# The place of ScalarE's table load for exp and ln in a token-tower kernel, with longer explicit instruction orders

## What was changed

`reloads` names `keep`, the first operation of `a_wkv2`, where it named `rise0`, the first of `a_wkv1`. The condition under which `a_wkv3` loads by hand now looks at the steps from `a_wkv2` on. The lists of PE, ACT, DVE and POOL are laid out anew; the steps in them are the same. Below are the function and, of the lists, the steady stretch around one chunk.

```diff
 def reloads(ch):
     order = places("act")
-    a, b = order.index(("a_wkv1", ch.base)), order.index(("a_wkv3", ch.base))
-    return ["rise0"] + ["log"] * any(step in ("a_r", "b_gate", "c_up0", "c_up1") for step, _ in order[a:b])
+    a, b = order.index(("a_wkv2", ch.base)), order.index(("a_wkv3", ch.base))
+    return ["keep"] + ["log"] * any(step in ("a_r", "b_gate", "c_up0", "c_up1") for step, _ in order[a:b])
...
     "pe": """
-        c_down.5 c_up1.6 a_r.9 b_key0.8 a_turn0.10 c_turn0.6 a_turn1.10 a_emb.10 b_key1.8 b_key2.8 b_key3.8
+        c_down.5 c_up1.6 a_r.9 b_key0.8 b_key1.8 c_turn0.6 a_turn0.10 a_turn1.10 b_key2.8 a_emb.10 b_key3.8
         b_gate.8 b_value.8 c_cols.7 a_cols.10 b_out.9 c_up0.7 a_k.10 c_turn1.6 a_v.10 b_cols.9 c_down.6 c_up1.7
...
     "act": """
-        c_cols.6 a_y.9 a_cols.9 a_part.9 c_up0.6 b_norm.8 a_k.9 a_v.9 c_sq0.6 c_turn1.5 b_cols.8 b_part.8
-        a_wkv1.9 c_up1.6 b_high.8 a_wkv2.9 a_r.9 a_turn0.10 c_sq1.6 a_turn1.10 c_turn0.6 b_key0.8 c_norm.7
-        a_emb.10 b_key1.8 b_key2.8 b_key3.8 b_gate.8 c_sqn.7 a_wkv3.9 a_norm.10 c_cols.7 a_y.10 a_cols.10
+        a_cols.9 a_part.9 a_y.9 c_up0.6 b_norm.8 a_k.9 c_turn1.5 a_v.9 c_sq0.6 b_cols.8 b_part.8 c_norm.7
+        a_wkv1.9 c_up1.6 b_high.8 a_wkv2.9 a_r.9 c_sq1.6 b_key0.8 a_turn0.10 a_turn1.10 b_key1.8 b_key2.8
+        a_emb.10 b_key3.8 c_turn0.6 c_sqn.7 a_wkv3.9 b_gate.8 a_norm.10 c_cols.7 a_cols.10 a_part.10 a_y.10
...
     "dve": """
-        c_norm.7 a_wkv4.9 b_value.8 c_split.7 b_x1.9 a_mix.10 c_stat.8 c_up0.7 c_quant0.7 a_wkv1.10 c_down.6
+        c_norm.7 a_wkv4.9 b_value.8 c_split.7 c_stat.8 b_x1.9 a_mix.10 c_up0.7 c_quant0.7 a_wkv1.10 c_down.6
```

More of the change, by code:

```diff
@@ L66 @@
     "pe": """
[L67 to L71, removed]
@@ L72 @@
-        b_key2.2 b_key3.2 b_gate.2 b_value.2 c_cols.1 a_cols.4 b_out.3 c_up0.1 a_k.4 c_turn1.0 a_v.4 b_cols.3
-        c_down.0 c_up1.1 a_r.4 b_key0.3 a_turn0.5 c_turn0.1 a_turn1.5 a_emb.5 b_key1.3 b_key2.3 b_key3.3
+        w_par.0 a_turn0.0 a_turn1.0 a_emb.0 a_cols.0 a_k.0 a_v.0 w_turn0.0 a_r.0 a_turn0.1 a_turn1.1 a_emb.1
+        a_cols.1 b_out.0 a_k.1 w_turn1.0 a_v.1 a_r.1 b_cols.0 a_turn0.2 a_turn1.2 a_emb.2 b_key0.0 b_key1.0
+        b_key2.0 b_key3.0 b_gate.0 b_value.0 w_turn2.0 a_cols.2 b_out.1 a_k.2 a_v.2 b_cols.1 a_r.2 a_turn0.3
@@ L74 @@
+        a_turn1.3 c_cols.0 a_emb.3 b_key0.1 b_key1.1 b_key2.1 b_key3.1 b_gate.1 c_up0.0 b_value.1 b_out.2
+        a_cols.3 a_k.3 b_cols.2 a_v.3 c_up1.0 a_r.3 b_key0.2 b_key1.2 c_turn0.0 b_key2.2 b_key3.2 a_turn0.4
+        a_turn1.4 b_gate.2 a_emb.4 b_value.2 c_cols.1 b_out.3 a_cols.4 c_up0.1 a_k.4 a_v.4 b_cols.3 c_turn1.0
+        c_down.0 c_up1.1 a_r.4 b_key0.3 b_key1.3 c_turn0.1 a_turn0.5 a_turn1.5 b_key2.3 a_emb.5 b_key3.3
         b_gate.3 b_value.3 c_cols.2 a_cols.5 b_out.4 c_up0.2 a_k.5 c_turn1.1 a_v.5 b_cols.4 c_down.1 c_up1.2
-        a_r.5 b_key0.4 a_turn0.6 c_turn0.2 a_turn1.6 a_emb.6 b_key1.4 b_key2.4 b_key3.4 b_gate.4 b_value.4
+        a_r.5 b_key0.4 b_key1.4 c_turn0.2 a_turn0.6 a_turn1.6 b_key2.4 a_emb.6 b_key3.4 b_gate.4 b_value.4
@@ L76 @@
         c_cols.3 a_cols.6 b_out.5 c_up0.3 a_k.6 c_turn1.2 a_v.6 b_cols.5 c_down.2 c_up1.3 a_r.6 b_key0.5
[L77 to L80, removed]
@@ L81 @@
-        b_key2.7 b_key3.7 b_gate.7 b_value.7 c_cols.6 a_cols.9 b_out.8 c_up0.6 a_k.9 c_turn1.5 a_v.9 b_cols.8
-        c_down.5 c_up1.6 a_r.9 b_key0.8 a_turn0.10 c_turn0.6 a_turn1.10 a_emb.10 b_key1.8 b_key2.8 b_key3.8
+        b_key1.5 c_turn0.3 a_turn0.7 a_turn1.7 b_key2.5 a_emb.7 b_key3.5 b_gate.5 b_value.5 c_cols.4 a_cols.7
+        b_out.6 c_up0.4 a_k.7 c_turn1.3 a_v.7 b_cols.6 c_down.3 c_up1.4 a_r.7 b_key0.6 b_key1.6 c_turn0.4
+        a_turn0.8 a_turn1.8 b_key2.6 a_emb.8 b_key3.6 b_gate.6 b_value.6 c_cols.5 a_cols.8 b_out.7 c_up0.5 a_k.8
@@ L83 @@
+        c_turn1.4 a_v.8 b_cols.7 c_down.4 c_up1.5 a_r.8 b_key0.7 b_key1.7 c_turn0.5 a_turn0.9 a_turn1.9 b_key2.7
+        a_emb.9 b_key3.7 b_gate.7 b_value.7 c_cols.6 a_cols.9 b_out.8 c_up0.6 a_k.9 c_turn1.5 a_v.9 b_cols.8
+        c_down.5 c_up1.6 a_r.9 b_key0.8 b_key1.8 c_turn0.6 a_turn0.10 a_turn1.10 b_key2.8 a_emb.10 b_key3.8
         b_gate.8 b_value.8 c_cols.7 a_cols.10 b_out.9 c_up0.7 a_k.10 c_turn1.6 a_v.10 b_cols.9 c_down.6 c_up1.7
-        a_r.10 b_key0.9 a_turn0.11 c_turn0.7 a_turn1.11 a_emb.11 b_key1.9 b_key2.9 b_key3.9 b_gate.9 b_value.9
+        a_r.10 b_key0.9 b_key1.9 c_turn0.7 a_turn0.11 a_turn1.11 b_key2.9 a_emb.11 b_key3.9 b_gate.9 b_value.9
@@ L85 @@
         c_cols.8 a_cols.11 b_out.10 c_up0.8 a_k.11 c_turn1.7 a_v.11 b_cols.10 c_down.7 c_up1.8 a_r.11 b_key0.10
[L86 to L94, removed]
@@ L95 @@
-        c_down.12 b_cols.15 c_up1.13 c_turn0.13 b_key0.15 b_key1.15 b_key2.15 b_key3.15 b_gate.15 b_value.15
-        c_cols.14 c_up0.14 c_turn1.13 c_down.13 c_up1.14 c_turn0.14 c_cols.15 c_up0.15 c_turn1.14 c_down.14
-        c_up1.15 c_turn0.15 c_turn1.15 c_down.15
+        b_key1.10 c_turn0.8 a_turn0.12 a_turn1.12 b_key2.10 a_emb.12 b_key3.10 b_gate.10 b_value.10 c_cols.9
+        a_cols.12 b_out.11 c_up0.9 a_k.12 c_turn1.8 a_v.12 b_cols.11 c_down.8 c_up1.9 a_r.12 b_key0.11 b_key1.11
+        c_turn0.9 a_turn0.13 a_turn1.13 b_key2.11 a_emb.13 b_key3.11 b_gate.11 b_value.11 c_cols.10 a_cols.13
@@ new lines @@
+        b_out.12 c_up0.10 a_k.13 c_turn1.9 a_v.13 b_cols.12 c_down.9 c_up1.10 a_r.13 b_key0.12 b_key1.12
+        c_turn0.10 a_turn0.14 a_turn1.14 b_key2.12 a_emb.14 b_key3.12 b_gate.12 b_value.12 c_cols.11 a_cols.14
+        b_out.13 c_up0.11 a_k.14 c_turn1.10 a_v.14 b_cols.13 c_down.10 c_up1.11 a_r.14 b_key0.13 b_key1.13
+        c_turn0.11 a_turn0.15 a_turn1.15 b_key2.13 a_emb.15 b_key3.13 b_gate.13 b_value.13 c_cols.12 a_cols.15
+        b_out.14 c_up0.12 a_k.15 c_turn1.11 a_v.15 b_cols.14 c_down.11 c_up1.12 b_key0.14 b_key1.14 c_turn0.12
@@ L98 @@
+        a_r.15 b_key2.14 b_key3.14 b_gate.14 b_value.14 c_cols.13 b_out.15 c_up0.13 c_turn1.12 c_down.12
+        b_cols.15 c_up1.13 b_key0.15 b_key1.15 c_turn0.13 b_key2.15 b_key3.15 b_gate.15 b_value.15 c_cols.14
+        c_up0.14 c_turn1.13 c_down.13 c_up1.14 c_turn0.14 c_cols.15 c_up0.15 c_turn1.14 c_down.14 c_up1.15
+        c_turn0.15 c_turn1.15 c_down.15
         """,
     "act": """
-        a_turn0.0 w_par.0 a_turn1.0 a_emb.0 a_norm.0 w_sq0.0 a_y.0 a_cols.0 a_part.0 w_sq1.0 w_key.0 a_k.0 a_v.0
@@ L101 @@
[L101 to L120, removed]
@@ L121 @@
-        c_turn0.5 b_key0.7 c_norm.6 a_emb.9 b_key1.7 b_key2.7 b_key3.7 b_gate.7 c_sqn.6 a_wkv3.8 a_norm.9
-        c_cols.6 a_y.9 a_cols.9 a_part.9 c_up0.6 b_norm.8 a_k.9 a_v.9 c_sq0.6 c_turn1.5 b_cols.8 b_part.8
-        a_wkv1.9 c_up1.6 b_high.8 a_wkv2.9 a_r.9 a_turn0.10 c_sq1.6 a_turn1.10 c_turn0.6 b_key0.8 c_norm.7
-        a_emb.10 b_key1.8 b_key2.8 b_key3.8 b_gate.8 c_sqn.7 a_wkv3.9 a_norm.10 c_cols.7 a_y.10 a_cols.10
-        a_part.10 c_up0.7 b_norm.9 a_k.10 a_v.10 c_sq0.7 c_turn1.6 b_cols.9 b_part.9 a_wkv1.10 c_up1.7 b_high.9
@@ L126 @@
[L126 to L135, removed]
@@ L136 @@
-        c_sqn.11 a_wkv3.13 a_norm.14 c_cols.11 a_y.14 a_cols.14 a_part.14 c_up0.11 b_norm.13 a_k.14 c_turn1.10
-        a_v.14 c_sq0.11 b_cols.13 b_part.13 a_wkv1.14 c_up1.11 b_high.13 a_wkv2.14 a_r.14 a_turn0.15 c_sq1.11
-        a_turn1.15 c_turn0.11 b_key0.13 c_norm.12 a_emb.15 b_key1.13 b_key2.13 b_key3.13 b_gate.13 c_sqn.12
-        a_wkv3.14 a_norm.15 c_cols.12 a_y.15 a_cols.15 a_part.15 c_up0.12 b_norm.14 a_k.15 c_turn1.11 a_v.15
-        b_cols.14 b_part.14 a_wkv1.15 c_sq0.12 a_wkv2.15 c_up1.12 c_norm.13 c_turn0.12 b_high.14 a_r.15
@@ L141 @@
-        b_key0.14 b_key1.14 c_sq1.12 b_key2.14 b_key3.14 b_gate.14 c_sqn.13 a_wkv3.15 c_cols.13 c_up0.13
-        b_norm.15 c_turn1.12 c_norm.14 c_sq0.13 b_cols.15 b_part.15 b_high.15 c_up1.13 c_turn0.13 b_key0.15
-        c_sq1.13 b_key1.15 b_key2.15 b_key3.15 b_gate.15 c_sqn.14 c_cols.14 c_up0.14 c_turn1.13 c_norm.15
-        c_sq0.14 c_up1.14 c_turn0.14 c_sq1.14 c_sqn.15 c_cols.15 c_up0.15 c_turn1.14 c_sq0.15 c_up1.15
-        c_turn0.15 c_sq1.15 c_turn1.15
+        w_par.0 a_turn0.0 a_turn1.0 a_emb.0 a_norm.0 w_sq0.0 a_y.0 a_cols.0 a_part.0 w_sq1.0 w_key.0 a_k.0 a_v.0
@@ new lines @@
+        w_turn0.0 a_wkv1.0 a_r.0 a_turn0.1 a_wkv2.0 a_turn1.1 w_sq2.0 w_sq3.0 a_emb.1 a_wkv3.0 a_norm.1 a_y.1
+        a_cols.1 a_part.1 a_k.1 w_turn1.0 a_wkv1.1 b_norm.0 a_v.1 a_wkv2.1 a_r.1 b_cols.0 a_turn0.2 b_part.0
+        a_turn1.2 b_high.0 w_sq4.0 w_sq5.0 a_wkv3.1 a_emb.2 b_key0.0 b_key1.0 b_key2.0 b_key3.0 a_norm.2
+        b_gate.0 a_y.2 w_turn2.0 a_cols.2 a_part.2 c_norm.0 b_norm.1 a_k.2 c_sqn.0 a_v.2 b_cols.1 b_part.1
+        b_high.1 a_r.2 a_turn0.3 a_turn1.3 a_wkv1.2 a_wkv2.2 a_emb.3 b_key0.1 b_key1.1 b_key2.1 c_cols.0
@@ new lines @@
+        b_key3.1 a_wkv3.2 b_gate.1 c_up0.0 a_y.3 a_norm.3 c_sq0.0 a_cols.3 a_part.3 b_norm.2 a_k.3 b_cols.2
+        b_part.2 a_v.3 a_wkv1.3 b_high.2 c_up1.0 a_wkv2.3 b_key0.2 c_sq1.0 b_key1.2 a_r.3 b_key2.2 a_turn0.4
```

(47 more changed lines are left out.)

50 lines of the change are left out of this document (30 added, 20 removed).

## What the kernel has to compute

```python
x: ids (16, 256);  D = 256, FF = 1024, INTER = 704
h = w0[ids] @ w1 * (ids != 0) * 16                      # E = 512 -> 256
a = layer_norm(layernorm(h), ln1)                       # part a
k, v = mixed(a, mix_k) @ wk, mixed(a, mix_v) @ wv       # mixed: each row with the row before it
r = sigmoid(mixed(a, mix_r) @ wr)
wkv = wkv_scan(k, v, time_decay, time_first)            # exponentials of running maxima, one division
x = layernorm(h) + (r * wkv) @ wo                       # part b
b = layer_norm(x, ln2)
kk = square(relu(mixed(b, cmix_k) @ cwk))
h = h + x + sigmoid(mixed(b, cmix_r) @ cwr) * (kk @ cwv)
n = layernorm(h)                                        # part c
g = silu(fp4(n) @ fp4(w_gate)) * (fp4(n) @ fp4(w_up))
out = h + fp4(g) @ fp4(w_down)                          # fp4: quantise and dequantise in blocks of 16
```

## Baseline

| | |
|---|---|
| median of 3 runs | 812.15 us (809.74 to 812.64) |
| the profiled execution: its time, its span | 811.32 us, 809.5 us |
| TensorE (PE) busy | 706.7 us, 87% |
| VectorE (DVE) busy | 628.4 us, 78% |
| ScalarE (ACT) busy | 601.2 us, 74% |
| GpSimd (POOL) busy | 163.9 us, 20% |
| chain of waits, by engine | PE 50%, ACT 20%, DVE 20%, issue 8% |

### Profiler output for the unedited kernel

One profiled execution on the slowest core, in us unless ns is written; L12 is line 12 of the kernel. 1 busy time (PEld: TensorE's weight loads), 2 busy tenths in 40 slices (PEclk: granted clock), 3 DMA queues, 4 the chain that ended last, 5 costly groups with the idle time before them and its releaser, 6 DMA issues.

```text
span 809.5 us, 11541 instructions
## 1 busy us (share of the span) xinstructions
PE 706.7 (87%) x3877; PEld 628.5 (78%) x3877; DVE 628.4 (78%) x1112; ACT 601.2 (74%) x1001; POOL 163.9 (20%) x336
## 2 busy tenths in 40 slices
...
GB/s 163 192 2 26 1 27 0 27 1 40 1 27 15 27 13 13 28 1 40 1 40 1 40 1 26 15 26 14 14 28 1 40 1 13 2 14 1 13 11 16
DMA packets 13382, 19.44 MB, mean 24 GB/s; under 512 B 982, under 2 KB 10764, under 8 KB 13324
## 3 DMA queue, kind: packets, MB, share of 16 engines
...
## 4 chain that ended last, share of the span: by engine, by line
PE 50%; ACT 20%; DVE 20%; issue 8%; DMA 1%; POOL 1%; DVEq 0%; ACTq 0%; POOLq 0%; SPq 0%
PE psB L663 13%; PE psC L721 9%; PE psC L746 7%; PE psA L654 7%; PE psB L690 5%; PE psA L628 4%; ACT take L887 3%; ACT L861 2%; ACT L868 2%; DVE hq L485 2%; DVE hq L488 2%; PE psC L736 2%; ACT keep L887 1%; ACT L887 1%; DVE mix L1038 1%
## 5 line engine op out<-in xcount | busy, mean ns | idle before, releaser
L663 PE MATMUL psB<-cwv_s,kkT 128*128 128x256 f32 x512 | 113.2, 379 | 0.0
L654 PE MATMUL psA<-mix,kvr_s 128*128 128x256 f32 x384 | 97.7, 402 | 16.7 <-DVE mix L1038 16.7
L663 PEld LDWEIGHTS psB<-cwv_s,kkT 128*128 128x128 f32 x512 | 96.7, 190 | 13.8 <-ACT kkT L921 0.3
L721 PE MATMUL psC<-up_hi,xq_hi 128*128 128x352 f32 x256 | 90.5, 354 | 8.6 <-DVE h L1166 5.0
L654 PEld LDWEIGHTS psA<-mix,kvr_s 128*128 128x128 f32 x384 | 75.2, 203 | 28.1 <-DVE mix L1038 18.9
L746 PE MATMUL psC<-downT,hqT 128*128 128x256 f32 x384 | 87.7, 386 | 0.4 <-DVE hq L1152 0.4
L721 PE MATMUL psC<-up_lo,xq_hi 128*128 128x352 f32 x256 | 84.3, 329 | 0.0
L721 PE MATMUL psC<-up_hi,xq_lo 128*128 128x352 f32 x256 | 84.3, 329 | 0.0
L746 PEld LDWEIGHTS psC<-downT,hqT 128*128 128x128 f32 x384 | 73.1, 194 | 10.8 <-DVE hq L1152 1.1
L690 PE MATMUL psB<-key_hi,cwk_hi 128*128 128x256 f32 x256 | 76.4, 298 | 3.8 <-DVE key_lo L1118 3.1
L564 POOL TENSOR_SCALAR sc_a<-mv_a 128x2 f32<-128x2 f32 x16 | 3.1, 193 | 363.9 <-DVE mv_a L1026 363.9
(11 more groups left out here) (173 smaller groups left out, 1666.7 us busy)
## 6 DMA issues: line engine op xcount, KB each, us to landing
...
rows<-L_tok_w,ids_now POOLq DMA_INDIRECT x32, 4.0
```

Source lines behind the costliest of these rows:

```text
L654: mm = nc.tensor.matmul(psA[:, A.slot(ch, name), d * T:(d + 1) * T], kvr_s[:, w, k, d * P:(d + 1) * P], mix[:, ch.parity, w, k], start=(k ...
L663: mm = nc.tensor.matmul(psB[:, B.slot(ch, name), q * D:(q + 1) * D], lhsT[:, k, q * P:(q + 1) * P], weight[:, k, :], start=(k == 0), stop= ...
L721: mm = nc.tensor.matmul(psC[:, C.slot(ch, name), f, 0:INTER // 2], a[:, k, t * P:(t + 1) * P], b[:, w, k, f * (INTER // 2):(f + 1) * (INTE ...
```

## Timing with the edit

Run time went down by 3.8%.

| | before | after |
|---|---|---|
| median | 812.39 us (4 runs) | 781.14 us (4 runs, 778.96 to 781.58) |
| ratio, 95% interval | | 0.9617 (0.959 to 0.9644) |
| profiled execution: its time, its span | 811.32, 809.5 us | 778.96, 777.2 us |
| TensorE busy | 706.7 us | 689.7 us, 89% |
| ScalarE busy | 601.2 us | 578.3 us, 74% |

The kernel is 31 us faster.

What follows compares the result with a forecast made beforehand. TensorE was taken as the bound, working 42.13 us of each 43.84 us period. At most 1.71 us over some 12.5 periods gave a 21 us ceiling; two thirds, 14 us, gave 798 us, range 788 to 809.

Steps and rivals of the forecast that it cites:

- The loads: ScalarE, per chunk: the loads ahead of Relu and the second Silu go, one at the gate's sigmoid comes; six become five.
- The copy of the r projection: ScalarE's copy, which TensorE's turning of the next rows waits for, moves forward by about 2 us.
- The ceiling: Steady stretch, some 12.5 periods: at most TensorE's idle 1.71 us per 43.84 us period can be won, 21 us in all.
- the two thirds: Share of the 21 us ceiling taken as the gain, 14 us, because the gate's new load and Ln step delay the norm.
- TensorE is the bound, with a gap once per chunk: Steady stretch: TensorE works 42.13 of 43.84 us; 1.53 of 1.71 us idle lie ahead of the turning of rows.
- a second key step ahead of the turns: TensorE's list: a second key step before it turns rows covers the same gap that the earlier r copy closes.
- The smaller gap that was feared: TensorE's column turn: the 1.28 us load and Ln step ahead of the gate delay the norm and may open a gap.
- Start and end: Outside the steady stretch: left unchanged in the forecast, though their lists move too, by a few us either way.

## Afterwards

### Why the prediction was wrong in size and right in direction

**Main cause.** 31 us were gained, and two thirds come from where one table load stands. With the hand-written load of the exp/ln table moved from the Relu step to the exponentials, all lists as before, the kernel took 789.1 us, a ratio of 0.9752. Relu ran without a load of its own under the exp/ln table before and under Silu's after, so Silu's table from the first up step now lasts until the second: one load of 1.28 us ahead of Relu and one ahead of Silu go. The Silu of the second up step starts 2.5 us after the first matmul of that step (402.47 to 405.00 us) where it started 4.2 us after it (416.21 to 420.39). Silu, the exponentials and the copy of the r projection lie in the loop of waits, described below, that sets the period. The new lists with the load left where it was took 800.24 us, ratio 0.9876, the remaining third. (The Trainium skill says of this, in "ScalarE: Activation LUTs", section "Table sets: the hidden batching unit", that cheap functions, relu among them, are in every set. The trace agrees: the Relu at 403.39 us runs without a load behind Silu.)

**The loads, counted right.** Forecast: two loads go, one comes at the gate's sigmoid, six become five per chunk. The trace shows five, 77 in all against 90. The copy of the r projection was to come about 2 us earlier; measured from the first matmul of the second up step it comes 1.7 us earlier (9.75 to 8.07 us). The two loads took 2.56 us, and ScalarE now waits 1.08 us ahead of the Relu operations for VectorE.

**The ceiling was the step that failed.** Forecast: TensorE works 42.13 us of a 43.84 us period, so at most 1.71 us per period can be won, 21 us in all, and two thirds of it, 14 us, are likely. The stretch it was meant for, from about 150 to 700 us, became 32.1 us shorter, so both the ceiling and the two thirds were too low. Two things were wrong with it.

First, busy time isn't a sum of work. The period fell by 2.0 us, to 41.83: of it 1.17 us are recorded idle time and 0.84 us busy time of the same matmuls at the same granted clock. A wait that is over before the modelled end of the matmul ahead of it counts as busy time. The output projection, 1.99 us busy before and 1.89 after, took 1.93 and 1.54 us from its start to the start of the next step; before, that next step started 0.06 us after VectorE had finished its operand, with no idle time recorded. Over ten periods with 2403 matmul records each way, recorded idle time gave 12.7 us and busy time 8.2, together 20.9 us. (The Trainium skill, in "Perfetto Trace Analysis", section "Identifying the Most-Contended Engine", calls matmul busy share a poor measure of the distance to the roofline since matmuls are pipelined. This trace fits: the same 2403 matmuls count 421.36 us before and 413.18 us after.)

Second, one period stood for all 12.5. The first and the last of them had longer waits. Before, TensorE waited 3.55 us ahead of a turning of rows at 157 us, for the same copy of the r projection; with the load moved alone it waited 1.01 us there, and after the change no wait is recorded. It also waited 3.10 us at 681 us and then had a mean granted clock of 0.56 over 7 us, which lies between its two levels of 1.2 and 2.4 GHz; after the change the longest wait from chunk 13's gate to chunk 14's is 1.23 us, and the clock stays at 1.00. So 11.2 of the 32.1 us lie outside the ten even periods: 6.8 ahead of them and 4.4 behind.

**"TensorE is the bound, with a gap once per chunk" is incomplete.** The forecast added that a second key step ahead of the turns covers the same gap. Done alone it covered the gap (1.53 to 0.16 us) and won nothing: 809.0 us against 808.7, period 43.84 us as before, with a new wait of 1.04 us ahead of the output projection. The period was set by a loop: second Silu, exponentials, copy of the r projection, square and quantising, scans, Ln step, VectorE's product, output projection, and back through TensorE's list to the second up step. It can be followed link by link in the chain of waits of that run, and in the kernel before the output projection also started 0.05 us after the product was done. TensorE's steps make up 17.7 of its 43.84 us; the gap was only a symptom. Taking loads out of the loop shortened the period; filling the gap didn't. A part of the loop after the change, from its chain of waits (start, length, what):

```profile
409.25 1.18 ACT L861
410.54 0.60 ACT rT L861
411.14 0.69 ACT square L956
411.93 0.90 DVE hq L485
...
414.58 0.70 DVE takev L1056
415.31 1.23 DVE takev L1059
416.53 1.12 DVE take L1059
...
423.17 1.28 ACT L868
...
425.78 1.28 ACT L927
427.07 0.60 ACT rr L927
427.67 0.99 ACT norm L814 x2
428.70 0.66 PE psA L637 x4
```

**The smaller gap that was feared came, but cost nothing.** Forecast: the new load delays the norm, and a third of the ceiling is lost to it. PE does wait 0.54 us for the norm. With the gate's sigmoid put back ahead of the Ln step, the load and that wait went, and the kernel took 781.65 us, ratio 0.9644 against 0.9617, no faster: a wait of 0.15 us for the recurrence's product stands in their place, and the period is 41.8 us either way.

**Start and end were left at zero, and that came out by luck.** The time ahead of chunk 3's k projection (142.20 and 144.15 us) grew by 2.0 us and the time behind chunk 14's gate fell by 2.2 us. The forecast allowed a few us either way, and the two happen to cancel.

**Open.** Which moves in the lists make their third wasn't isolated. With the lists alone, 4.8 of 10.3 us lie between chunks 13 and 14; on top of the moved load they bring only 1.5 us there and 6.5 us in the ten even periods. In the end, VectorE's addition of chunk 11 put one place ahead moved the wait from one PE step to the next and left 811.26 us against 808.7. That the loop set the period rests on two things: the chain of waits, and the gap that was filled for nothing. In the kernel before, the profile's own chain follows the other branch, TensorE's list from the turning of rows to the output projection; both branches reach that projection within 0.05 us of each other, and only the filled gap, which took 1.37 us out of TensorE's branch, decides between them. How much the low clock costs by itself isn't shown, as it never came without a long wait. The one experiment that shortened ScalarE's part of the loop without touching a load opened a new wait instead: it put only ScalarE's square ahead of the rows' copy, with the load moved and without TensorE's part of the new order, and the period grew from 42.4 to 42.8 us.
